# The output product of an RWKV block moved into the next chunk's projections

## The diff under test

Three things are altered, all in the first phase.

- The 8 `Wo` products of chunk j-1 are issued by TensorE in chunk j: two ahead of each of the first four projection groups. Those of the last chunk follow after the loop.
- VectorE's 8 additions of them to `x_buf` are made in pairs, one pair ahead of each of the first four scan groups.
- `outpre` of a group is written two groups later instead of one. The write into `zA` then follows it, behind one more drain, and the write of `den_1` gets its own wait for the last reciprocal.

```diff
                         ve.wait_ge(sem["s_act"], idx + 1)
-                        ve.tensor_mul(zA_s[pg], ek_s[idx % 3], gsl(r_sb, g))
+                        if g >= 2:
+                            outpre_g(g - 2)
                         ve.tensor_copy(SA_e[pg][:, 0:1], a02[q][:, g:g + 1])
                         ve.tensor_copy(SB_e[pg][:, 0:1], b02[q][:, g:g + 1])
-                        if g >= 1:
-                            outpre_g(g - 1)
+                        ve.drain()
+                        ve.tensor_mul(zA_s[pg], ek_s[idx % 3], gsl(r_sb, g))
                         ve.drain()
...
+                        if idx >= 1:
+                            ve.wait_ge(sem["s_rec"], idx)
                         ve.scalar_tensor_tensor(
                             out=den_1, in0=ek_s[idx % 3], scalar=euv[:, g:g + 1],
...
-                    if j >= 1:
-                        for cg in range(G):
+                    def resid_pair(i):
+                        for cg in (2 * i, 2 * i + 1):
                             ve.wait_ge(sem["t_wo"], 8 * (j - 1) + cg + 1)
                             ve.tensor_add(gsl(x_buf[(j - 1) % 3], cg),
...
                     for g in range(6):
+                        if j >= 1 and g < 4:
+                            resid_pair(g)
                         scan_group(g)
...
                     scan_group(7)
+                    outpre_g(G - 2)
                     outpre_g(G - 1)
...
                     def wo_cg(cg):
-                        cgidx = 8 * j + cg
+                        cgidx = 8 * (j - 1) + cg
...
+                    if j >= 1:
+                        te.wait_ge(sem["v_out"], 8 * (j - 1) + 8)
+                        if j == 1:
+                            te.wait_ge(sem["s_wcast"], 24)
                     for og in range(G):
+                        if j >= 1 and og < 4:
+                            wo_cg(2 * og)
+                            wo_cg(2 * og + 1)
                         proj_og(og)
                     if j + 1 < NCH:
                         stats(j + 1)
                         bcasts(j + 1)
-                    te.wait_ge(sem["v_out"], 8 * j + 8)
-                    if j == 0:
-                        te.wait_ge(sem["s_wcast"], 24)
-                    for cg in range(G):
-                        wo_cg(cg)
...
+                te.wait_ge(sem["v_out"], 64)
+                for cg in range(G):
+                    cgidx = 8 * 7 + cg
...
+                    ins.then_inc(sem["t_wo"], 1)
```

More of the change, by code:

```diff
@@ L478, in _ @@
                         bcasts(j + 1)
-                    te.wait_ge(sem["v_out"], 8 * j + 8)
-                    if j == 0:
-                        te.wait_ge(sem["s_wcast"], 24)
-                    for cg in range(G):
-                        wo_cg(cg)
-                    def wo_cg(cg):
-                        cgidx = 8 * j + cg
+                    def wo_cg(cg):
+                        cgidx = 8 * (j - 1) + cg
+                te.wait_ge(sem["v_out"], 64)
+                for cg in range(G):
+                    cgidx = 8 * 7 + cg
+                    if cgidx >= 2:
+                        te.wait_ge(sem["v_res"], cgidx - 1)
+                    for hg in range(G):
+                        ins = te.matmul(
+                            gsl(ps_wo, cg % 2),
+                            wo_bf[:, hg * 1024 + cg * D:hg * 1024 + (cg + 1) * D],
+                            gsl(outpre, hg),
+                            start=(hg == 0), stop=(hg == G - 1))
+                    ins.then_inc(sem["t_wo"], 1)
             @blk.gpsimd
```

## What the kernel has to compute

```python
# xn = layernorm(x); per batch element, C = 1024, HIDDEN = 3072
k = einsum('btc,hc->bth', xn, Wk);  r = einsum('btc,hc->bth', xn, Wr);  v = r
w = -exp(time_decay)
y = wkv_scan(w, time_first, k, v)          # first-order recurrences over t, per channel
attn = einsum('bth,ch->btc', sigmoid(r) * y, Wo)
gate, up = xn @ wg.T / 127, xn @ wu.T / 127
ffn = (silu(gate) * up) @ wd.T / 127
out = x + attn + ffn
```

## Baseline

| what | value |
|---|---|
| median of three runs | 2097.38 us |
| profiled execution: its own time | 2091.16 us |
| its span, slowest core | 2089.6 us |
| PE (TensorE matmul) busy | 1502.9 us (72%) |
| DVE (VectorE) busy | 843.7 us (40%) |
| ACT (ScalarE) busy | 385.8 us (18%) |
| from 250 to 850 us (first phase, steady): PE, DVE, ACT busy per 100 us | 52 to 58, 72 to 73, 27 to 29 |
| from 1200 us to the end (second phase): PE busy | 857.76 of 890 us |

### One profiled run, no edit

How to read it: one execution, slowest core, us unless ns; L and a number is a source line. 1 busy time by engine, 2 the same in 40 slices (tenths; PEclk the granted TensorE clock), 3 DMA queues, 4 the chain that set the end, 5 groups by cost and what they waited for, 6 DMA issues and landing times.

```text
span 2089.6 us, 17880 instructions; the slowest of 8 cores (2079.3 to 2089.6 us)
## 1 busy us (share of the span) xinstructions
PE 1502.9 (72%) x6368; PEld 635.1 (30%) x6368; DVE 843.7 (40%) x1403; ACT 385.8 (18%) x645; POOL 21.5 (1%) x28
## 2 busy tenths in 40 slices
PE   1355555564646465532559999999999999999997
PEld 0112222221212121211223444444444444444443
DVE  2286868686868685832332111111111111111111
ACT  2441414040414041400001010110101101011110
POOL 0000000000000000000000000000000000000000
PEclk8586868686969696866889999999999999999998
DMA  6500202020203010136663200202002020110201
GB/s 191 173 18 31 70 22 79 16 86 7 94 0 101 0 61 7 54 123 205 194 201 101 101 1 21 81 19 83 1 21 81 21 81 1 51 50 21 81 1 41
DMA packets 49783, 135.37 MB, mean 65 GB/s; under 512 B 2592, under 2 KB 10784, under 8 KB 49696
## 3 DMA queue, kind: packets, MB, share of 16 engines
q1 hardware_dynamic: 39072, 92.29, 14.0%
q0 software_dynamic: 10624, 41.94, 5.6%
HBM read 92.28 MB, written 41.94 MB: 64 GB/s over the span
## 4 chain that ended last, share of the span: by engine, by line
PE 45%; DMA 7%; DVE 2%; issue 0%; DVEq 0%; SPq 0%; POOL 0%; POOLq 0%
PE psB_gu L651 15%; PE psB_gu L659 14%; PE psB_d L688 9%; PE psB_d L672 7%; DMA stg<-wgT 3%; DMA stg<-wuT 3%; DMA stg<-wdT 2%; DVE pb L614 1%; DVE wubf L596 0%; DVE wgbf L596 0%; PE psB_d L679 0%; DVE wdbf L596 0%; DVE pb L621 0%; POOL out_cm L699 0%; DVE h_act L606 0%
## 5 line engine op out<-in xcount | busy, mean ns | idle before, releaser
L651 PE MATMUL psB_gu<-xnb,wgbf 128*128 128x512 bf16 x1536 | 371.2, 385 | 65.0 <-DVE wubf L596 65.0
L606 DVE SCALAR_TENSOR_TENSOR h_act<-psB_gu,silu 128x512 bf16<-128x512 f32 x192 | 132.6, 690 | 613.4 <-PE psB_gu L659 613.4
L659 PE MATMUL psB_gu<-xnb,wubf 128*128 128x512 bf16 x1536 | 364.1, 380 | 0.0
L636 ACT ACTIVATE silu<-psB_gu 128x512 f32<-128x512 f32 x192 | 114.7, 597 | 953.0 <-PE psB_gu L651 953.0
L672 PE MATMUL psB_d<-h_act,wdbf 128*128 128x512 bf16 x736 | 193.0, 385 | 53.8 <-DVE wdbf L596 31.0
L651 PEld LDWEIGHTS psB_gu<-xnb,wgbf 128*128 128x128 bf16 x1536 | 152.3, 99 | 253.2 <-issue 77.2
L443 PE MATMUL ps_wo<-outpre,wo_bf 128*128 128x512 bf16 x512 | 144.5, 452 | 93.6 <-DVE x_buf L350 68.1
L659 PEld LDWEIGHTS psB_gu<-xnb,wubf 128*128 128x128 bf16 x1536 | 150.8, 98 | 183.3 <-issue 3.5
L688 PE MATMUL psB_d<-h_act,wdbf 128*128 128x512 bf16 x768 | 178.4, 397 | 22.4 <-DVE pb L614 22.4
L458 PE MATMUL ps_k<-xn_buf,wk_bf 128*128 128x512 bf16 x512 | 131.2, 402 | 87.8 <-ACT k_sb L203 76.9
L467 PE MATMUL ps_r<-xn_buf,wr_bf 128*128 128x512 bf16 x512 | 130.4, 401 | 0.0
(11 more groups left out here) (115 smaller groups left out, 956.8 us busy)
## 6 DMA issues: line engine op xcount, KB each, us to landing
x_buf<-x_cm SPq DMA_DIRECT2D x8, 2048.0 KB, 10.5
pt_scr<-x_buf POOLq DMA_DIRECT2D x8, 2048.0 KB, 9.5
pb<-pt_scr SPq DMA_DIRECT2D x8, 2048.0 KB, 8.7
out_cm<-pb POOLq DMA_DIRECT2D x8, 2048.0 KB, 7.5
stg<-wgT SPq DMA_DIRECT2D x24, 512.0 KB, 4.3
stg<-wuT SPq DMA_DIRECT2D x24, 512.0 KB, 4.3
stg<-wdT SPq DMA_DIRECT2D x24, 512.0 KB, 4.3
xn_scr<-xn_buf POOLq DMA_DIRECT2D x8, 1024.0 KB, 11.4
```

The costliest lines, as they stand in the source:

```text
L606: ve.scalar_tensor_tensor(out=h_act[:, hg * TC:(hg + 1) * TC], in0=up_sl(hg), scalar=1.0 / 127.0, in1=silu[hg % 2], op0=Alu.mult, op1=Alu. ...
L636: sc.activation(out=silu[hg % 2], in_=gate_sl(hg), func=Act.Silu, scale=1.0 / 127.0).then_inc(sem["s_sil"], 1)
L651: ins = te.matmul(gate_sl(hg), wgbf[:, gc * HID + hg * D:gc * HID + (hg + 1) * D], gsl(xnb, gc), start=(gc == 0), stop=(gc == G - 1))
L659: ins = te.matmul(up_sl(hg), wubf[:, gc * HID + hg * D:gc * HID + (hg + 1) * D], gsl(xnb, gc), start=(gc == 0), stop=(gc == G - 1))
```

## On the chip

New time over old: 0.976, so faster.

The changed kernel takes 2044.23 us against 2095.08 us for the kernel before: a ratio of 0.976, with a 95% interval of 0.9748 to 0.9773. That is 51 us, or 2.4%, faster.

What follows compares the result with a forecast made beforehand. VectorE, busy 72%, was taken to set the first phase's pace; net 5.3 us at seven handovers (37 us) and 3.6 us in eight chunks (29 us) sum to 66 us, so about 2031 us, range 2014 to 2054 us.

Steps and rivals of the forecast that it cites:

- handover, up to the first scan group: From last layer-norm write to first scan group: 23.4 us falls to some 11 us, 12.3 us sooner.
- three pairs of additions between groups, with their drains: Three pairs of VectorE additions now stand between scan groups, costing 4.4 us with their drains.
- wait of the first `outpre` write for the products: First outpre write waits for all eight products, the last two starting during the third pair's addition: about 2.6 us.
- groups: reciprocal waits, end of chunk, drains: Writing outpre a group later hides 4.2 us on L219 and about 0.7 at chunk's end, less drains: net 3.6 us.
- That scanning would begin 12.3 us sooner, seven times: At seven handovers TensorE does only two products and one projection group before scanning, which begins 12.3 us sooner.
- The slow first matmuls that it counted on: TensorE coming from idle needs about 4.2 us for its first ten matmuls, then 0.215 us for each later one.
- That the first `outpre` write would wait 2.6 us: New wait at first outpre write: two products at 1.7 us, less the rest of the third pair, about 2.6 us.
- That deferring `outpre` would hide 4.2 us of waits and cost drains: In the scan groups, writing outpre a group later hides 4.2 us of L219 waits; extra drains cost some 1.3 us.
- The 1.3 us for eight drains: Eight extra VectorE drains from writing outpre a group later cost some 1.3 us, an estimate.
- The danger named, TensorE staying slow through the first four groups: Slower case: slow TensorE adds over 20 us to a chunk, about 2190 us; chance of slower 0.02.
- Its 16 us for a group: With TensorE slow, the loop of additions, two products, projection group and ScalarE takes some 16 us instead of 8.
- a forecast gain of 66 us: Sum over the first phase: 37 us at seven handovers and 29 us in eight chunks.

## Looking back

### Why the prediction came out a little too fast

The main cause of the measured gain is that six of the eight output products left the stretch between the layer norm of a chunk and its first scan group, in which VectorE mostly waits. In the chunk compared the stretch shrank from 23.49 to 11.63 us. On the slowest cores of the two profiled runs the seven stretches together shrank by 79 us. Of that, VectorE's additions between the scan groups put 30 us back and the new wait of `outpre` for the last two products 23. Writing `outpre` a group later takes some 32 us off the scan groups, and the wait for the next chunk's statistics costs 8. So in this kernel the two halves of the change weigh about the same.

With the deferral of `outpre` alone the kernel took 2064.14 us against 2095.35, 31 us less, and the moved products bring 20 us on top of it. With the products moved alone (and a second buffer for two slices of `outpre`, without which that order locks up) it took 2036.48 us, 59 us less. The whole change gains 51 us, less than the moved products do when that buffer is there, because with one buffer the wait for the last two products stays; the buffer put into the changed kernel took another 19 us off.

The prediction was 2031 us; 2044.23 us were measured, within its range. Its terms for one chunk:

| term | predicted | measured |
|---|---|---|
| handover, up to the first scan group | -12.3 us | -11.9 us |
| three pairs of additions between groups, with their drains | +4.4 us | +4.2 us |
| wait of the first `outpre` write for the products | +2.6 us | +3.3 us |
| groups: reciprocal waits, end of chunk, drains | -3.6 us | -3.8 us |
| wait for the statistics | none | +1.3 us |
| sum | -8.9 us | -6.8 us |

- *That scanning would begin 12.3 us sooner, seven times.* Right to 0.5 us in the chunk shown. The slow first matmuls that it counted on are in the trace of the kernel before: after 10.78 us of idle TensorE's first ten take from 400.27 to 404.49, 4.22 us, at a granted clock of 0.50, and the 37 weight loads behind them 7.94 us, 0.215 us each, at 0.99 (times from the earlier trace rows, clocks from the last section). In the changed kernel's chunk shown, after 11.22 us of idle, the first ten take from 378.91 to 383.00, 4.09 us. The two products take 5.55 us in all (predicted 5.5), the projection group 3.62 (384.29 to 387.91, predicted 3.5), and from its end to the scan group at 390.01 pass 2.10 us (predicted 2.1). But the last handover gained only 8.2 us (19.7 to 11.5). No squares lie in it, because no chunk is left to prepare; in the others 4.4 us of squares held up the first additions, and with them the products, in the kernel before. Seven times 12.3 us would be 86 us, and the trace has 79.
- *That the first `outpre` write would wait 2.6 us.* The mechanism was right, and its size was too small. The trace has 3.34 us. The last two products start when the fifth of the eight additions has freed their buffer, and they take 3.61 us where the sum had 3.4. The signals on either side add time that it left out: TensorE starts 0.1 to 0.2 us after the addition, and VectorE 0.2 us after the products. Over seven chunks that is 5 us. With a second buffer for two slices the wait fell to 1.60 us, and the kernel with the whole change took 2025.25 us.
- *That deferring `outpre` would hide 4.2 us of waits and cost drains.* Right: five waits of 0.80 us are gone. The 1.3 us for eight drains was an estimate. In the first group of the chunk shown, 0.89 us pass from its first instruction to its first scan before (418.49 to 419.38) and 1.06 us after, with the extra drain (390.01 to 391.07): 0.17 us, eight times 1.4 us.
- *What the prediction did not contain* is the wait for the next chunk's statistics: 1.44 us in the chunk shown, 8 us in all. Two things make it together. VectorE asks for them 12.8 us after its fourth scan group where it asked after 14.2 to 14.3 us, since its waits for reciprocals are gone. And the last projection group, which runs ahead of the statistics, was slow in 45 of 56 cases: in the chunk shown its `ps_k` matmuls took 3.38 us at a granted clock of 0.51, against 1.89 us at 1.00 in the group before. Where it was not slow the statistics came 12.6 us after the fourth scan group, and no wait exceeded 0.03 us in either kernel. Where it was slow they came after 13.9 to 14.3 us, which cost 0.16 us before and costs 1.3 to 1.5 us now. With the statistics put ahead of that group, the kernel took 2037.14 us, 7 us less.
- *The danger named, TensorE staying slow through the first four groups,* did not come: in the chunk shown, all of the first four projection groups take 1.89 us for 8 matmuls of each kind, where the slow group took 3.38. Its 16 us for a group were an estimate: 32 matmuls at the 0.42 us of the slow ten in the kernel before (4.22 us) and the 2.1 us to VectorE make 15.6.

The three terms that were off make the miss: 7.5 us in the handovers, 5 in the wait for the products and 8 in the wait for the statistics. The additions and the deferral give some 4 back, so that of a forecast gain of 66 us about 50 are left, and 51 were measured. The time itself was only 13 us off, because the kernel before ran 2 us faster in the comparison than the 2097.38 us that the forecast started from.

The halves do not add: 31 and 59 us make 90, and both with the second buffer gain 70. With the products moved, the additions fill three of the five reciprocal waits already (0.80 us falls to 0.20, 0.40 and 0.20 us), which is 1.6 us a chunk that the deferral can't gain a second time. And VectorE then reaches the third group earlier and waits 1.60 us there instead of 0.70. Together that is 2.5 us, seven times 17 us of the 20.

### What to carry to other kernels

Work of one engine that another waits for between two stages can go in portions into the next stage, where the waiting engine has its own work. Then look for the buffer that now lives longer: its single copy is the next wait, here 3.34 us a chunk, and a second copy of a quarter of it was enough to remove half. When one engine becomes faster, check also every result it reads with little slack: a slow matmul group that cost VectorE 0.16 us before cost it 1.3 to 1.5 us once it asked 1.5 us sooner.

### What the runs showed of the hardware

TensorE in the kernel before, first ten matmuls after 10.78 us of idle and those behind them (length, busy time and count by engine, granted clock, DMA):

```profile
400.27:404.50 4.23, 4.23 (x11) 1.48 (x12) 1.00 (x2) 0.00 (x0) 0.00 (x0) 0.50 0.00 0
404.50:412.90 8.40, 8.40 (x40) 3.86 (x39) 2.89 (x5) 0.00 (x0) 0.00 (x0) 0.99 0.00 0
```

In the changed kernel the slow stretch ends after 4.09 us (378.91 to 383.00), and the next five weight loads take 0.96 us:

```profile
383.00 0.96 PEld L450 LDWEIGHTS ps_wo<-outpre,wo_bf 128*128 128x128 bf16 x5
```

At the start of the handover, over its eight cores and seven handovers, the first ten took 3.6 to 4.3 us, each time after 11.1 to 11.6 us of idle.

Busy share and granted clock of TensorE in stretches of the changed kernel (length, busy time and count by engine, clock, DMA):

```profile
417.70:421.20 3.50, 3.50 (x17) 1.46 (x15) 3.42 (x5) 0.22 (x1) 0.01 (x1) 1.00 1.01 362
421.20:424.10 2.90, 0.14 (x1) 0.00 (x0) 2.67 (x9) 1.79 (x4) 0.00 (x0) 0.95 1.02 373
424.10:427.30 3.20, 3.12 (x8) 1.16 (x9) 3.13 (x4) 1.67 (x3) 0.00 (x0) 0.51 0.89 245
427.30:429.20 1.90, 1.90 (x10) 0.69 (x7) 1.82 (x7) 0.55 (x1) 0.00 (x0) 1.00 0.91 170
```

After a pause of 2.84 us behind a stretch at 1.00, the granted clock was 0.51 for one group of eight matmuls (424.18 to 427.56), and 1.00 in the next. The same place with a second `outpre` buffer shows a pause of 1.10 us and 1.00 in the group behind it:

```profile
417.70:418.90 1.20, 0.10 (x2) 0.03 (x2) 1.13 (x2) 1.20 (x3) 0.00 (x0) 1.00 1.02 358
418.90:420.60 1.70, 1.70 (x8) 0.78 (x9) 1.70 (x2) 1.58 (x3) 0.00 (x0) 1.00 1.02 253
```

The length of a pause alone doesn't decide: in the kernel before, the clock stayed at 1.00 through the group that followed a pause of 3.54 us (440.5 to 444.1 us), and stood at 0.78 and then 0.60 in the group after the next pause of the same length (447.7 to 453.0 us). Over eight cores and seven chunks the last projection group of a chunk was slow in 14 of 56 cases in the kernel before, in 45 in the changed kernel, and in 2 with the second `outpre` buffer; why so often in the changed kernel is not shown. Where it was slow, the statistics that hang on it came 1.3 to 1.7 us later (13.9 to 14.3 us after the fourth scan group, against 12.6), with the same instructions.
